# Order of the first maxima and splits, halves of the first chunk, pieces of the last output

## The diff under test

- On VectorE the reductions of a projection tile now come ahead of its split and its norm pieces.
- In the last projection chunk the maxima take turns in four PSUM banks rather than two.
- The rounding of the q weights starts after the last up product of FFN 1; the splits of the k and v weights stand behind tiles 0 and 3 of the first projection chunk.
- A chunk's first product waits for each half of the normalised operand by itself.
- Chunk 0 is loaded in two halves; its centring, squaring and first sums are in halves too; the first sign weights are loaded ahead of the scales.
- The last output chunk is evicted feature tile by feature tile as its products end, and stored in four transfers.

```diff
--- before.py
+++ after.py
...
+    def vector_first(self, dve, st):
+
+        nc, x, work = self.nc, st.x[0], self.work
+        for h, loaded in ((0, st.first_half), (1, st.loaded[0])):
+            dve.wait_ge(loaded, 16)
+            nc.vector.tensor_tensor(work[:, h, :], x[:, 2 * h, :], x[:, 2 * h + 1, :], ALU.add).then_inc(self.first, 1)
+        dve.wait_ge(self.first, 2)
+        nc.vector.tensor_tensor(self.sum[:], work[:, 0, :], work[:, 1, :], ALU.add).then_inc(self.dve, 2)
+        for k in (2, 3):
+            self.vector(dve, k, 0, None, None, None)
+        dve.wait_ge(self.pe, 1)
+        mean = self.mean_ps[:].unsqueeze(1).to_broadcast([P, DT // 2, CH])
+        for h in range(2):
+            nc.vector.tensor_tensor(self.cent[:, HALF[h], :], x[:, HALF[h], :], mean, ALU.subtract).then_inc(self.first, 1)
+        for h in range(2):
+            dve.wait_ge(self.first_squared, h + 1)
+            nc.vector.tensor_tensor(work[:, 2 * h, :], work[:, 2 * h, :], work[:, 2 * h + 1, :], ALU.add).then_inc(self.first, 1)
+        dve.wait_ge(self.first, 6)
+        nc.vector.tensor_tensor(self.sum[:], work[:, 0, :], work[:, 2, :], ALU.add).then_inc(self.dve, 3)
+        for k in range(7, NV):
+            self.vector(dve, k, 0, None, st.lo[0][:], st.hi[0][:])
+
+    def square_first(self, act):
+        for h in range(2):
+            act.wait_ge(self.first, 3 + h)
+            ins = self.nc.scalar.activation(self.work[:, HALF[h], :], self.cent[:, HALF[h], :], ACT.Square)
+            ins.then_inc(self.first_squared, 1)
+        act.sem_inc(self.act, 1)
+
...
         self.loaded = [c.sem(f"x_loaded{i}") for i in range(2)]
-        self.stored = c.sem("x_stored")
+        self.stored, self.first_half = c.sem("x_stored"), c.sem("x_first_half")
...
+    def load_first(self, sp, src):
+        for h, sem in ((0, self.first_half), (1, self.loaded[0])):
+            sp.dma_start(self.x[0][:, HALF[h], :], chunk(src, 0)[:, HALF[h], :]).then_inc(sem, 16)
+
...
+
+    def wait_half(self, pe, N, h):
+
+        pe.wait_ge(self.norm.dve, NV * N + NV - 1 + h)
...
+
+    def in_pieces(self, n):
+        return self.oproj is not None and n == NCH - 1
+
+    def store_pieces(self, sp, n):
+        for dt in range(DT):
+            sp.wait_ge(self.last_out, dt + 1)
+            sp.dma_start(chunk(self.x_out, n)[:, dt, :], self.st.out[:, dt, :]).then_inc(self.st.stored, 16)
...
             oproj.split_lo(dve, n + 2)
-        dve.wait_ge(self.hid_used, n * HT + HT)
+        if not self.in_pieces(n):
+            dve.wait_ge(self.hid_used, n * HT + HT)
         if N % NCH or self.oproj:
...
         for dt in range(DT):
+            if self.in_pieces(n):
+                dve.wait_ge(self.last_ready, dt + 1)
             ins = nc.vector.scalar_tensor_tensor(st.out[:, dt, :], self.down_ps[dt][:], self.vecs["down"][:, dt:dt + 1],
                                                  st.x[N % 2][:, dt, :], ALU.mult, ALU.add)
-        ins.then_inc(self.down_read, 1)
+            if self.in_pieces(n):
+                ins.then_inc(self.last_out, 1)
+        if not self.in_pieces(n):
+            ins.then_inc(self.down_read, 1)
...
         _, _, pe_at, add_at = self.steps(n)
-        pe.wait_ge(st.norm.dve, NV * (N + 1))
         for ht in range(HT + LAG):
...
                 for dt in range(DT):
+                    if ht == 0 and dt % 2 == 0:
+                        st.wait_half(pe, N, dt // 2)
                     for i, part in enumerate((st.hi, st.lo)):
...
                                                stop=(h == HT - 1 and i == 1))
-                ins.then_inc(self.hid_used, 1)
+                    if h == HT - 1 and self.in_pieces(n):
+                        ins.then_inc(self.last_ready, 1)
+                if h < HT - 1 or not self.in_pieces(n):
+                    ins.then_inc(self.hid_used, 1)
             if ht in pe_at and oproj and self.ahead(n):
...
 BEFORE = (0, 32, 64)
+LATE_SPLIT = {0: DT, 3: DT + 1}
 W_PARTS = [(0, slice(i * P, (i + 1) * P)) for i in range(DT)] + [(1, slice(0, D)), (2, slice(0, D))]
...
-    def split_lo_weights(self, dve):
-        for i, (w, cols) in enumerate(W_PARTS):
-            dve.wait_ge(self.w_rounded, i + 1)
-            self.nc.vector.tensor_tensor(self.w_lo[:, w, :, cols], self.w_st[w][:, :, cols], f32(self.w_hi[:, w, :, cols]),
-                                         ALU.subtract).then_inc(self.w_split, 1)
-
-    def round_weights(self, act):
+    def split_lo_weights(self, dve, i):
+        w, cols = W_PARTS[i]
+        dve.wait_ge(self.w_rounded, i + 1)
+        self.nc.vector.tensor_tensor(self.w_lo[:, w, :, cols], self.w_st[w][:, :, cols], f32(self.w_hi[:, w, :, cols]),
+                                     ALU.subtract).then_inc(self.w_split, 1)
+
+    def round_weights(self, act, i):
+        w, cols = W_PARTS[i]
         act.wait_ge(self.w_loaded, 48)
-        for w, cols in W_PARTS:
-            self.nc.scalar.activation(self.w_hi[:, w, :, cols], self.w_st[w][:, :, cols], ACT.Copy).then_inc(self.w_rounded, 1)
+        self.nc.scalar.activation(self.w_hi[:, w, :, cols], self.w_st[w][:, :, cols], ACT.Copy).then_inc(self.w_rounded, 1)
...
         which, i = t // 4, t % 4
-        if t == 0:
-            pe.wait_ge(st.norm.dve, NV * (N + 1))
         if n == 0 and (which == 0 or i == 0):
...
         for dt in range(DT):
+            if t == 0 and dt % 2 == 0:
+                st.wait_half(pe, N, dt // 2)
             for a, b in PARTS3:
...
+    def first_bank(self, n):
+        return self.m_ps[n % MR] if n >= FOUR_FROM else self.m_ps[2 + n % 2]
+
     def first_block(self, dve, n):
-        self.reduce_block(dve, n, self.m_ps[2 + n % 2], n // UNITS, n % UNITS // QC, n % QC)
+        self.reduce_block(dve, n, self.first_bank(n), n // UNITS, n % UNITS // QC, n % QC)
...
             pe.wait_ge(self.loaded[T], PER)
-        if n >= 2:
+        if n >= FOUR_FROM + 2:
+            pe.wait_ge(self.m_read, n - 3)
+        elif 2 <= n < FOUR_FROM:
             pe.wait_ge(self.m_read, n - 1)
...
             pe.wait_ge(self.neg_dve, NEG)
-        self.maxima(self.m_ps[2 + n % 2], T, n % UNITS // QC, n % QC)
+        self.maxima(self.first_bank(n), T, n % UNITS // QC, n % QC)
...
 FIRST_TURN = (NCH - 1, 6)
+FOUR_FROM = FIRST_FROM[NCH - 1, 0]
...
             def _(sp):
-                st.load(sp, 0, xT)
+                st.load_first(sp, xT)
+                signs1.load(sp, SIGN_ORDER[0])
                 sp.dma_start(up_s[:], up_scale).then_inc(const_loaded, 16)
...
                 sp.dma_start(out_s[:], output_scale).then_inc(const_loaded, 16)
-                for q in SIGN_ORDER[:6]:
+                for q in SIGN_ORDER[1:6]:
                     signs1.load(sp, q)
...
                         oproj.load(sp, n + 2)
+                    if ffn2.in_pieces(n):
+                        ffn2.store_pieces(sp, n)
+                        continue
                     sp.wait_ge(ffn2.down_read, n + 1)
...
                     ffn2.store(sp, n)
-                sp.wait_ge(st.stored, 16 * 2 * NCH)
+                sp.wait_ge(st.stored, 16 * (2 * NCH + DT - 1))
...
             def _(dve):
+                norm.vector_first(dve, st)
                 dve.wait_ge(const_loaded, 48)
...
                 dve.wait_ge(scale_set, 1)
-                st.wait_loaded(dve, 0)
-                for k in range(NV):
-                    st.vector_norm(dve, k, 0)
                 for n in range(NCH):
...
-                qkv.split_lo_weights(dve)
+                for i in range(DT):
+                    qkv.split_lo_weights(dve, i)
                 for n in range(NCH):
...
                     for t in range(NT):
-                        qkv.vector(dve, n, t)
                         for b in range(FIRST_AT.get((n, t), 0)):
                             att.first_block(dve, FIRST_FROM[n, t] + b)
+                        qkv.vector(dve, n, t)
+                        if n == 0 and t in LATE_SPLIT:
+                            qkv.split_lo_weights(dve, LATE_SPLIT[t])
                         if (n, t) == (FIRST_TURN[0], FIRST_TURN[1] - 1):
...
             def _(act):
+                signs1.make(act, 0)
+                norm.square_first(act)
+                signs1.make(act, 4)
+                st.scalar_norm(act, 1, 0)
+                signs1.make(act, 1)
+                signs1.make(act, 5)
+                st.scalar_norm(act, 2, 0)
+                st.scalar_norm(act, 3, 0)
                 act.wait_ge(const_loaded, 48)
-                for k, qs in enumerate(((0,), (4,), (1, 5), ())):
-                    for q in qs:
-                        signs1.make(act, q)
-                    st.scalar_norm(act, k, 0)
                 for n in range(NCH):
...
+                act.wait_ge(ffn1.up_ready, NCH * HT)
+                for i in range(DT):
+                    qkv.round_weights(act, i)
                 act.wait_ge(ffn1.hid_used, NCH * HT)
-                qkv.round_weights(act)
```

(4 more changed lines are left out.)

## The program it belongs to

```python
x = x + 0.5 * ffn(layernorm(x));  x = x + attention(layernorm(x));  x = x + 0.5 * ffn(layernorm(x))

def attention(x):
    q, k, v = heads(x @ w_q.T), heads(x @ w_k.T), heads(x @ w_v.T)
    probs = softmax(q @ k.T / sqrt(32))
    return merge(probs @ v) @ w_o.T

def ffn(x):
    hidden = relu((x @ sign(up_weight).T) * up_scale)
    return (hidden @ sign(down_weight).T) * down_scale * output_scale
```

## Baseline

| | |
|---|---|
| time, median of 3 runs | 3118.62 us (3116.81 to 3118.83) |
| profiled execution: its own time, its span | 3113.91 us, 3112.0 us |
| mean granted TensorE clock over the span | 0.986 |
| PE busy | 2973.2 us (96%) |
| DVE busy | 2038.0 us (65%) |
| ACT busy | 1613.9 us (52%) |
| L737 DVE TENSOR_REDUCE, row maxima, x2048 | 683 ns each |
| L369 DVE TENSOR_TENSOR, a 128x512 split, x256 | 688 ns each |
| L390 DVE, four evictions of the last output | 2.73 us |

### Profiler output for the unedited kernel

The page is one execution under the profiler, slowest core; times in us unless marked ns, Lnnn a source line. Parts: engine busy times, 40 slices in busy tenths (PEclk is TensorE's granted clock), DMA queues, the critical chain, the costliest instruction groups (busy, mean ns, idle before and its releaser), DMA issues.

```text
span 3112.0 us, 38839 instructions
## 1 busy us (share of the span) xinstructions
PE 2973.2 (96%) x14768; PEld 1964.9 (63%) x14768; DVE 2038.0 (65%) x3044; ACT 1613.9 (52%) x2851; POOL 1331.3 (43%) x489
## 2 busy tenths in 40 slices
PE   6999999998799999999999999999999889999998
PEld 4888887876555555555555555555555447888887
DVE  4555556766587777777787777787877234555552
ACT  5344443322166666666666666666666553333333
POOL 0000000000078787878787878788888700000000
PEclk9999999999899999999999999999999989999999
DMA  4110012563287888888888787878787754222200
GB/s 141 62 55 28 28 55 88 186 214 119 84 203 170 192 179 195 177 192 177 190 177 193 174 197 172 200 173 197 178 194 181 192 148 120 57 55 54 55 28 28
DMA packets 184891, 428.54 MB, mean 138 GB/s; under 512 B 89728, under 2 KB 90752, under 8 KB 148224
## 3 DMA queue, kind: packets, MB, share of 16 engines
q0 software_dynamic: 32400, 235.94, 32.7%
q1 hardware_dynamic: 152304, 190.11, 22.0%
HBM read 121.91 MB, written 67.63 MB: 61 GB/s over the span
## 4 chain that ended last, share of the span: by engine, by line
PE 71%; ACT 9%; DMA 6%; DVE 5%; POOL 4%; issue 4%; SPq 0%; ACTq 0%; POOLq 0%; DVEq 0%
PE bank L426 15%; PE bank L445 15%; PE bank L830 12%; PE bank L802 9%; PE bank L553 8%; ACT att_p L786 8%; PE bank L806 6%; DMA att_dma_acc<-att_p 5%; POOL att_acc L710 4%; PE bank L317 3%; DVE att_row_max L737 2%; PE bank L851 2%; PE bank L846 1%; DVE norm_inv L108 1%; ACT head_total L228 0%
## 5 line engine op out<-in xcount | busy, mean ns | idle before, releaser
L737 DVE TENSOR_REDUCE att_row_max<-bank 128x1 f32<-128x512 f32 x2048 | 1258.5, 683 | 383.5 <-PE bank L806 379.9
L786 ACT ACTIVATE att_p<-bank 128x512 f32<-128x512 f32 x2048 | 1047.0, 620 | 585.2 <-PE bank L802 573.2
L710 POOL TENSOR_TENSOR att_acc<-att_acc,att_p 128x2048 f32<-128x2048 f32 x217 | 993.4, 4578 | 222.9 <-ACT att_p L786 218.4
L802 PE MATMUL bank<-att_q,att_k 98*128 98x512 f32 x2048 | 852.7, 418 | 30.2 <-ACT att_p L786 25.6
L806 PE MATMUL bank<-att_k,att_q 96*128 96x512 f32 x2048 | 815.9, 400 | 48.8 <-DVE att_row_max L737 38.0
L802 PEld LDWEIGHTS bank<-att_q,att_k 98*128 98x128 f32 x2048 | 385.9, 189 | 403.1 <-issue 210.2
L830 PE MATMUL bank<-att_p,att_v 128*32 128x512 f32 x4096 | 502.1, 608 | 0.0
L806 PEld LDWEIGHTS bank<-att_k,att_q 96*128 96x128 f32 x2048 | 390.5, 191 | 123.6 <-DVE att_row_max L737 45.3
L369 DVE TENSOR_TENSOR ffn_hid_lo<-ffn_hid,ffn_hid_hi 128x512 fp32r<-128x512 f32 x256 | 176.1, 688 | 430.7 <-ACT ffn_hid_hi L404 412.8
L401 ACT ACTIVATE ffn_hid<-bank,up_s 128x512 f32<-128x512 f32 x256 | 176.1, 688 | 474.8 <-PE bank L426 474.2
L426 PE MATMUL bank<-hi,ffn_up_w 128*128 128x512 f32 x1024 | 402.7, 393 | 20.3 <-DVE lo L122 15.3
(11 more groups left out here) (89 smaller groups left out, 2215.9 us busy)
## 6 DMA issues: line engine op xcount, KB each, us to landing
att_dma_acc<-att_p POOLq DMA_DIRECT2D x225, 1024.0 KB, 7.6
x<-x_after_ffn SPq DMA_DIRECT2D x16, 1024.0 KB, 7.4
att_q<-q_hi SPq DMA_DIRECT2D x64, 256.0 KB, 4.2
att_k<-k_hi SPq DMA_DIRECT2D x64, 256.0 KB, 8.9
x<-xT SPq DMA_DIRECT2D x8, 1024.0 KB, 7.1
x_after_ffn<-x_out SPq DMA_DIRECT2D x8, 1024.0 KB, 9.3
q_hi<-qkv_o_hi SPq DMA_DIRECT2D x32, 256.0 KB, 2.0
q_lo<-qkv_o_lo SPq DMA_DIRECT2D x32, 256.0 KB, 2.5
```

The costliest lines, as they stand in the source:

```text
L710: self.nc.gpsimd.tensor_tensor(self.acc[H % 2][:], a[:], self.prob[kt % PR][:], ALU.add).then_inc(self.summed, 1)
L737: self.nc.vector.tensor_reduce(self.row_max[odd][:, qt, q:q + 1], m[:], axis=AX.X, op=ALU.max).then_inc(self.m_read, 1)
L786: self.nc.scalar.activation(self.prob[kt % PR][:, q * CH:(q + 1) * CH], self.s_ps[S_BANK[kt * QC + q]][:], ACT.Exp, scale=SCALE).then_inc( ...
L802: self.nc.tensor.matmul(self.s_ps[S_BANK[i]][:], self.k_st[H % NB][0:KM, kt * P:(kt + 1) * P], self.q_st[H % NB][0:KM, q * CH:(q + 1) * CH ...
```

## Timing with the edit

Run time went down by 1.6%.

| | before | after |
|---|---|---|
| time, median of 4 runs each | 3118.66 us | 3066.77 us (3064.07 to 3069.61) |
| ratio, 95% interval | | 0.9835 (0.9818 to 0.9852) |
| profiled execution: time, span | 3113.91, 3112.0 us | 3064.07, 3062.3 us |
| first FFN 1 product starts | 33.37 us | 28.34 us |
| first to last projection product | 511.3 to 860.4 us: 349.1 us | 507.6 to 818.8 us: 311.2 us |

The change took 51.9 us off the median.

A forecast was written before the change was run, and what follows sets the result against it. It took TensorE in the projections to be held by maxima reductions queued on in-order VectorE behind norm pieces and splits. Projections 32, start and second FFN 4.5, end 4, summed as 40 us: 3079 us, range 3067 to 3095 us.

The forecast's parts named there:

- the terms 14, 12.4 and 6: Projections: 14 us from five stalls, 12.4 us of last-chunk idle, 6 us of slow clock; together 32 us.
- Stalls of projection chunks 4 to 6: Five TensorE waits for VectorE's reductions: maxima taken first cut them from 26.0 to about 12 us, a gain of 14 us.
- Stalls of the last chunk: Last projection chunk: with reductions first and four banks, TensorE's 12.4 us of idle go.
- what a stall costs beside its recorded wait: Projections: TensorE runs at a low granted clock after stalls, 0.77 around one; estimated 6 us back.
- Start: Chunk 0: overlapped halves 1.5 us, sum 1 us earlier, first product needing half of lo; about 3.5 us.
- Second FFN: Where the second FFN starts like the first, 1 us more.
- End: Last output chunk: evictions under the last products save 1.4 us, a quarter-size last transfer about 2.5 us; 4 us in the sum.
- Weight splits: They move behind the wait for x; counted as nothing, since evictions still stand ahead of the first split.
- The way to the other side: Saved waits return at the next bank or operand, late splits delay statistics: no 32 us, about 3121 us; within 0.2% 0.03, slower 0.02.

## Looking back

### Why the prediction was right in direction and short in size

The kernel became 51.9 us faster (3118.66 to 3066.77 us). The forecast was 3079 us, a gain of 40 us, in a range of 3067 to 3095 us: the direction and the place were right, the sum was about 12 us short, and the measured median stands at the low edge of the range. Of the 12 us, 5.5 lie in the projections (37.9 us in the traces, the terms 14, 12.4 and 6 forecast), 1.7 in the start, the second FFN and the end, 1.5 in the attention (not told from scatter, below), 2.2 in the step from the traces (49.7 us) to the medians, and 0.9 in the sum itself, whose terms add up to 40.9 and not 40.

**Main cause of the outcome.** VectorE works in order. In the kernel before, the reductions that free the PSUM banks of TensorE's score tiles (the maxima) stood behind the same tile's split and up to 8 us of norm pieces. Putting them first, and nothing else, took the kernel before from 3118.3 to 3078.4 us, 39.9 of the 51.9 us. TensorE's waits for reductions went from 38.0 us in eleven to 10.6 us in five, in that kernel as in the full change.

**Stalls of projection chunks 4 to 6: forecast 26.0 us down to about 12, measured 10.6.** The reasoning held: with a tile's reductions taken first TensorE gets one to two tiles further before it needs a bank whose reduction stands behind norm pieces, so 6.9 us became 2.5, and 3.8 us became 1.5.

**Stalls of the last chunk: forecast 12.4 us gone, and they went (six of 2.0 us), but not for the reason given.** The prediction joined the two banks and the order, and credited four banks with it. With the order kept and two banks again the kernel took 3067.0 us against 3066.8, and no stall returned. In that chunk the old order made a tile's first reduction wait for ScalarE's rounding (0.6 us) and the split (0.7 us) after the tile's last product, although the score tile had been ready since the middle of the tile. Reduced first, the two maxima of the middle are read while TensorE still works on the tile's second half, and two banks are enough: four reductions and a split need about 3.1 us of VectorE, and the tile 3.7 us of TensorE. Four banks would have earned their place only under the old order (18.0 us there). Two tiles of before, on TensorE and on VectorE:

```profile
805.44 1.10 PE L806 MATMUL bank<-att_k,att_q 96*128 96x512 f32 x2 [2.01 <-DVE att_row_max L737]
811.79 1.10 PE L806 MATMUL bank<-att_k,att_q 96*128 96x512 f32 x2 [2.01 <-DVE att_row_max L737]
```

```profile
810.45 0.69 DVE L517 TENSOR_TENSOR qkv_o_lo<-bank,qkv_o_hi 128x512 fp32r<-128x512 f32 x1 [3.18 <-ACT qkv_o_hi L528]
811.06 2.56 DVE L737 TENSOR_REDUCE att_row_max<-bank 128x1 f32<-128x512 f32 x4
```

and a tile after:

```profile
794.91 0.63 PE L867 MATMUL bank<-att_k,att_q 96*128 96x512 f32 x2
798.62 0.63 PE L867 MATMUL bank<-att_k,att_q 96*128 96x512 f32 x2
```

```profile
795.34 1.29 DVE L795 TENSOR_REDUCE att_row_max<-bank 128x1 f32<-128x512 f32 x2 [0.57 <-PE bank L867]
796.55 0.68 DVE L575 TENSOR_TENSOR qkv_o_lo<-bank,qkv_o_hi 128x512 fp32r<-128x512 f32 x1
```

**The step that was short in size: what a stall costs beside its recorded wait, forecast 6 us, all of it as slow clock; it was 10.5 us.** The projections gave 37.9 us in the traces, of which 27.4 us were waits. About 3.8 of the other 10.5 us are not the clock. The lines above are 6.35 us apart before and 3.71 us after, 2.64 us per tile, and between them TensorE ran at full pace; 2.01 us are the recorded wait, and the other 0.63 us go before and after it, in part because the second tile of the pair waits for its own bank (its weight load waits 0.41 us more for a reduction, and the two tiles take 1.10 us in place of 0.63 us). Six such tiles make 3.8 us, a term that the prediction did not have. The 6.7 us that remain are by this reckoning the slow clock, close to the forecast. They stand beside about 23 us less at half clock (42 to 19 us), in part of which TensorE stood idle. After the stall of 6.87 us products began 0.43 us apart and only later 0.23 us apart, at a granted clock of one half and then full (1.2 and 2.4 GHz). This was tested: products that nobody reads, put into the five long stalls of the kernel before, held the clock at 1.00 where it had been 0.77. That made the kernel 9.9 us faster (0.9966, 0.9956 to 0.9976) and its projections 7.2 us shorter, though each wait still ended with the same reduction. The forecast read the clock near one stall and estimated the rest from it; its size came out about right.

The Trainium skill ("TensorE: Matmul & The Clock Gate", Part 1) says that the default state is the throttled one and that activity releases it; by that rule, filling a stall keeps the clock up, and the run with fillings agrees, with 1.00 against 0.77. The same section gives 426.7 ns from start to start of 512-column products at the slow clock and 215.7 ns at the full one. The trace agrees on the first (0.43 us) and has 0.23 us for the second, and 0.23 us is what is used here.

**Start: forecast 3.5 us, 3.7 us left at the first projection product, by another split than forecast.** Overlapped halves and the earlier first sum brought the first product 5.0 us forward: the mean was there 2.8 us sooner rather than 1 us, since VectorE no longer waits for the scale vectors and each half of x landed sooner; from the mean to the sum of the squares it took 1.2 us less, and from there to the first product 1.1 us less. Then 1.3 us went back: before, products ran at the slow pace for 3 us from the first one, and after for 6 us, as these lines of TensorE's timeline after show:

```profile
28.34 0.76 PE L480 MATMUL bank<-hi,ffn_up_w 128*128 128x512 f32 x1 [10.71 <-DVE lo L123]
28.91 0.63 PE L480 MATMUL bank<-lo,ffn_up_w 128*128 128x512 f32 x1
...
33.60 0.63 PE L480 MATMUL bank<-hi,ffn_up_w 128*128 128x512 f32 x1
34.02 0.54 PE L480 MATMUL bank<-lo,ffn_up_w 128*128 128x512 f32 x1
34.41 0.39 PE L480 MATMUL bank<-hi,ffn_up_w 128*128 128x512 f32 x1
```

That loss looks like scatter between executions and not like a price of the earlier start: in the kernel with VectorE's order put back and the start of the change, the first product began at 29.00 us, products were slow for 3 us, and the first projection product came at 506.9 us, 4.4 us ahead of before. In the four traces of kernels with this start the first product came at 28.3 to 29.1 us, so the 5.0 us are the best case of them.

**Second FFN: forecast 1 us, 2.3 us in the traces**, from the last score product to the last product of all; the wait for the normalised operand went from 3.5 to 2.2 us. **End: forecast 4 us, 4.2 us in the traces**: from the last product's start to the end 8.5 us before and 4.3 us after. The evictions and stores after (VectorE, then the issues of the stores):

```profile
3057.12 2.73 DVE L440 SCALAR_TENSOR_TENSOR x_out<-bank,down_s,x 128x512 f32<-128x512 f32 x4 [3.97 <-PE bank L499]
3057.90 2.31 SPq L407 DMA_DIRECT2D outT<-x_out  x4
```

The evictions end 1.5 us after the last product in place of 2.8 us. All parts but the maxima, together, were worth 11.8 us (3119.8 to 3108.0 us with order and banks put back; 8.4 to 15.6 us by the interval), against about 8.5 us forecast for them.

**Weight splits: forecast nothing, measured nothing.** The first projection product waited 3.5 us before and after, as the evictions of FFN 1's last output still stand ahead of the first split. With order and banks put back and the late splits kept, the projections took 350.1 us against 349.1 before.

**The way to the other side** (each saved wait turns up at the next bank) came in part: the 10.6 us that are left are such waits. It was small because TensorE had one to two more tiles of products to do before it met them.

What stays open: the attention was 1.5 us shorter in the profiled execution after. Its score products took 1663 to 1670 us from first to last over the seven kernels' traces, so this isn't told from scatter.

### What to carry to other kernels

On an in-order engine, put first the instruction that frees another engine's buffer, ahead of long pieces with slack; here one reordered line gave 40 us, while two more buffers on top gave 0.2 us. Before adding buffers, look whether the reader of the buffer stands behind something that could be later. Price a TensorE stall as its idle time, the slow products after it, and what is lost just before and after the recorded wait: the distance from one tile to the next tells the whole of it, here 2.64 us where the recorded wait was 2.01 us. The mean granted clock of the whole stage shows how much time was slow, but it also counts time in which TensorE was idle.

### What the runs showed of the hardware

Adding 100 products to the kernel before made it 9.9 us faster (7.5 to 13.7 us by the interval), since they kept TensorE at its full clock through five stalls. The six stalls of 2.0 us of the last chunk were alike in three traces, and over the 43 us that hold them the granted clock was 0.92 in the kernel before, 0.92 in the one with order and banks put back and 0.88 in the one with fillings: short stalls cost some clock too, not each time the same. At the start 7 to 14 products ran at the slow pace in the seven traces, 3 to 6 us, with the same products on TensorE: 7 and 14 of them in two kernels whose start is the same. A gain or loss of 1 to 2 us there, read from one trace each, says nothing of a change.
